# A graph network's edge products on eight cores: the first y from PSUM, v and u made twice, the first tile in pieces, other warm-up data, tiles 8 to 11 loaded singly

## The chip, the cores and the metric

The kernel runs on the 8 cores of one Trainium2 chip, as two dies of four cores. Every core runs the same program on its own data, and no core waits for another. The metric is device time in microseconds (us) of the slowest core.

## The reference: what is computed

`x` is (64, 128, 64), `adj` is (64, 128, 128); all of it is float32. Each core takes 8 of the 64 graphs.

```python
e_in = jnp.concatenate([innode, outnode], axis=-1)      # x[b, i] beside x[b, j], for all i, j
node2edge = jax.nn.relu(e_in @ W_e1 + b_e1)
edge2edge = jax.nn.relu(node2edge @ W_e2 + b_e2)
out = jnp.einsum('bij,bijh->bjh', adj, edge2edge)
out = jax.nn.relu(out @ W_n1 + b_n1)
out = jax.nn.relu(out @ W_n2 + b_n2)
out = jnp.concatenate([x, out], axis=-1) @ W_out + b_out
x = _layernorm(x + out, axis=-1)
```

## The kernel before

The first layer splits into two parts: `v` (one column per node i) and `u` (one column per node j, with the bias). For each node j of a graph, y(j) = relu(v + u[:, j]) is a 128x128 block (hidden by i). The second layer is z = W_e2 applied to y. The third step multiplies by `adj` and sums over i.

The work is cut into 128 tiles of 8 nodes j (16 tiles for each of the 8 graphs). Two tiles are a pair. On each engine the order is written out by hand:

- **TensorE (PE)** makes each tile's z in two halves of 4 nodes (L550): one float32 product of 128x512, which the trace shows as two records, each with a weight load (PEld) ahead of it. z lies in a ring of three tiles in PSUM, so the halves of tile t wait for `z_free` of tile t-3. Between the tiles PE also makes v and u of later graphs (L525) and the node layers.
- **GpSimd (POOL)** makes v + u for whole pairs (L289, 16 nodes at once) from pair 2 on, into a ring of five pairs, `y_ring`. **ScalarE (ACT)** puts the relu over it in place (L328), and also sums half of the products (L338).
- **VectorE (DVE)** makes max(z, -b) * adj with its sum (L463), called "edges" below. The tiles of adj come in through SP's DMA queue (L215 for the first eight tiles, 512 KB each; L233 for chunks of two tiles).

**The start** (tiles 0 to 3) goes otherwise, as there is nothing yet for POOL to be ahead with. PE runs 11 small bf16 products of zeros (L602), then v and u of graph 0 from the first packet (L514, L515, into `first_ps`, a part of the PSUM tensor `act_bank`), then 7 more products of zeros, then the z of tile 0. ACT copies v and u to SBUF (`first_vu`, L386) and reports `first_saved`. After that DVE (L431) and ACT (L310) share the 32 y of tiles 0 to 3: DVE has nodes 0, 1, 4, 5 of tiles 0 and 1 and all of tile 3, ACT the rest. DVE reads v in PSUM and u in SBUF. POOL waits for `first_saved` too and then starts on pair 2. DVE makes its edges only after its last y.

A semaphore counts each: `first_y_dve`, `first_y_act` for the first y, `y_sum` and `y_ready` for later pairs, `z_ready` for z halves.

Of the kernel before, what the change touches and what calls it, by code (L numbers as in the profile page):

```python
# [5 lines left out]
ALU = mybir.AluOpType  # L6
ACT = mybir.ActivationFunctionType
# [12 lines left out]
FIRST_TILES = 8  # L20
# [3 lines left out]
DVE_FIRST, ACT_FIRST = (0, 1, 4, 5), (2, 3, 6, 7)  # L24
LATE = 2
RELU_LEAD = (3, 4, 5, 6, 7, 7)
WARM_FIRST, WARM_NEXT = 11, 7
# [6 lines left out]
ACT_VU, ACT_ROWS = ((0, 3), (1, 7), (3, 3), (5, 3)), (1, 3)  # L34
PACK_CHUNK, X_CHUNK, NAT_CHUNK = 9, (11, 21, 36), (16, 32, 48, 56, 60)
# [6 lines left out]
def build_gnn(nc, x_ones, adj_t, adj_rows, adj_n, adj_first, pack, edge_pack, node_pack, out_pack, out):  # L42
# [11 lines left out]
    with ExitStack() as ctx:  # L54
# [46 lines left out]
        root_in = sb("root_in", [N, 1])  # L101
        zeros = sb("zeros", [H, 2 * N], BF16)
# [3 lines left out]
        first_ps = act_bank[:, 0:2 * N]  # L106
        first_sums = act_bank[:, 2 * N:4 * N].rearrange("p (s n) -> p s n", s=2)
        node_bank = ps("node_bank", [H, BANK])

# [12 lines left out]
        adj_in = [sem(f"adj_in_{s}") for s in range(A_RING)]  # L122
        vu_done = sem("vu_done")
# [88 lines left out]
        def _(sp):  # L212
# [31 lines left out]
            for t in range(FIRST_TILES):  # L244
                first_tile(t)
                if t == 5:
                    sp.dma_start(x_sb[:, 0:1], x_ones[:, 0:1]).then_inc(x0_in, DMA)
                    x_part(0)
            for c in range(FIRST_TILES // CHUNK, CHUNKS):
                adj_chunk(c)  # L250
                if c in X_CHUNK:
                    x_part(X_CHUNK.index(c) + 1)
                if c in NAT_CHUNK:
                    nat_part(NAT_CHUNK.index(c))
                if c == PACK_CHUNK:
# [47 lines left out]
        def _(act):  # L303
# [3 lines left out]
            def first_y(tile, nodes):  # L307
                for n in nodes:
                    j = tile * TJ + n
                    ins = nc.scalar.activation(y_ring[:, tile // 2, tile % 2 * TJ + n, :], first_vu[:, 0, :],  # L310
                                               ACT.Relu, bias=first_vu[:, 1, j:j + 1])
                    if n % HALF == HALF - 1:
                        ins.then_inc(first_y_act, 1)
# [75 lines left out]
            first_y(0, ACT_FIRST)  # L389
            first_y(1, ACT_FIRST)  # L390
            first_y(2, range(TJ))
# [30 lines left out]
        def _(dve):  # L422
# [4 lines left out]
            dve.wait_ge(first_saved, 1)  # L427
            for tile, nodes in ((0, DVE_FIRST), (1, DVE_FIRST), (3, range(TJ))):
                for n in nodes:
                    j = tile * TJ + n  # L430
                    ins = nc.vector.tensor_scalar(y_ring[:, tile // 2, tile % 2 * TJ + n, :], first_ps[:, 0:N],  # L431
                                                  first_vu[:, 1, j:j + 1], 0.0, ALU.add, ALU.max)
                    if n % HALF == HALF - 1 or n % HALF == 1 and nodes == DVE_FIRST:
                        ins.then_inc(first_y_dve, 1)
# [76 lines left out]
        def _(pe):  # L511
            def first_products():
                pe.wait_ge(first_pack_in, DMA)
                nc.tensor.matmul(first_ps[:, 0:N], w_v, first_x, start=True, stop=True)  # L514
                nc.tensor.matmul(first_ps[:, N:2 * N], w_u, first_x, start=True, stop=True).then_inc(vu_done, 1)  # L515

            def vu_products(part):
                lo, hi = PARTS[part]
                pe.wait_ge(x_in[part], DMA)
                if part == 1:  # L520
                    pe.wait_ge(rows_saved, 1)
                if part > 1:
# [12 lines left out]
            def z_half(tile, half):  # L535
                pair = tile // 2
                if tile < FIRST_Y:
                    if tile != 2:
                        pe.wait_ge(first_y_dve, 2 * min(tile, 2) + half + 1)
                    if tile != 3:  # L540
                        pe.wait_ge(first_y_act, 2 * tile + half + 1)
                elif half == 0 and tile % 2 == 0:
                    pe.wait_ge(y_ready, pair + 1 - FIRST_Y // 2)
# [5 lines left out]
                if tile < ALL - 1 or half == 0:  # L549
# [50 lines left out]
            def keep_busy(times):  # L600
                for _ in range(times):
                    nc.tensor.matmul(rows(z_ps[:, 0, 0:2, :]), zeros[:, 0:H], zeros[:], start=True, stop=True)  # L602

            pe.wait_ge(zeros_set, 1)
            keep_busy(WARM_FIRST)
            first_products()
            keep_busy(WARM_NEXT)
# [63 lines left out]
```

## Time and profile before

| | us |
|---|---|
| median of 3 runs | 276.26 (276.12 to 276.27) |
| the profiled execution | 276.15 |
| its span on the slowest cores, 5 and 7 | 274.3 |
| spans of the other cores | 273.5 to 273.9 |
| PE busy on core 5 | 267.8 (98%) |
| DVE, ACT, POOL busy on core 5 | 248.2, 238.8, 225.3 |

A span runs from a core's first instruction to its last; 1.85 us of the profiled execution's time lie outside it. Times in rows are counted from the start of the core's span. "Granted clock" is the share of PE's full clock that the chip let through; a PE that has not been raised yet to its upper level (2.4 GHz, from 1.2) still shows 1.00 there, and is told by the length of its records.

### The profile page before, as it was taken

What the parts mean: (1) busy time and instruction counts of PE and PEld (TensorE: products, weight loads), DVE (VectorE), ACT (ScalarE), POOL (GpSimd) and SP (SyncE); (2) the same over time, 40 slices, a digit from 0 to 9 for tenths busy, and PEclk for the clock granted to TensorE, in tenths of its full rate; (3) what the DMA queues carried; (4) which work ended last, traced back from release to release, by engine and by line L of the source; (5) the groups of instructions that cost most, each with busy time, mean ns of one, the idle gap of its engine ahead of it and who ended that gap; (6) DMA issues with size and microseconds to landing.
All of it is one profiled execution on the core that took longest, in us unless ns stands there. A gap on an engine that the chain in (4) does not pass through costs nothing.

```text
span 274.3 us, 3891 instructions; the slowest of 8 cores (273.5 to 274.3 us)
## 1 busy us (share of the span) xinstructions
PE 267.8 (98%) x616; PEld 123.6 (45%) x616; DVE 248.2 (90%) x1318; ACT 238.8 (87%) x917; POOL 225.3 (82%) x77
## 2 busy tenths in 40 slices
PE   8999999999999999999999999999999999999992
PEld 5444444444444445444444444544444444544451
DVE  3998999899799887988999978899999999999993
ACT  5999989888889877997988878799999999999992
POOL 3999999889698778787888969889999999999000
PEclk9988888888888888888888888999999999999996
DMA  6999999999999999999888676877999995000000
GB/s 163 315 307 352 336 342 333 346 330 352 327 326 363 339 333 285 307 297 300 254 266 274 229 258 204 270 238 265 297 283 293 303 309 204 0 11 1 2 0 10
DMA packets 12475, 68.78 MB, mean 251 GB/s; under 512 B 2395, under 2 KB 3746, under 8 KB 4770
## 3 DMA queue, kind: packets, MB, share of 16 engines
q1 hardware_dynamic: 12450, 68.53, 77.8%
q14 instruction: 20, 0.16, 0.2%
q8 instruction: 5, 0.08, 0.1%
HBM read 68.26 MB, written 0.26 MB: 250 GB/s over the span
## 4 chain that ended last, share of the span: by engine, by line
PE 96%; DVE 2%; issue 0%; ACT 0%
PE z_ps L550 89%; PE z_ps L602 1%; PE node_bank L525 1%; DVE z_ps L463 1%; DVE prod L463 1%; PE node_bank L580 1%; PE node_bank L588 1%; PE node_bank L584 1%; PE node_bank L597 1%; PE node_bank L560 1%; ACT node L368 0%; PE z_ps L597 0%; PE act_bank L588 0%; PE act_bank L584 0%; PE act_bank L514 0%
## 5 line engine op out<-in xcount | busy, mean ns | idle before, releaser
L550 PE MATMUL z_ps<-y_ring,edge_sb 128*128 128x512 f32 x510 | 250.8, 655 | 0.0
L289 POOL TENSOR_TENSOR y_ring<-vu 128x2048 f32<-128x2048 f32 x56 | 201.2, 3607 | 23.2 <-PE z_ps L550 23.2
L463 DVE SCALAR_TENSOR_TENSOR prod<-z_ps,neg_b_e,adj_wide 128x256 f32<-128x256 f32 x392 | 173.3, 480 | 16.9 <-PE z_ps L550 9.1
L550 PEld LDWEIGHTS z_ps<-y_ring,edge_sb 128*128 128x128 f32 x510 | 105.9, 209 | 132.0 <-issue 108.8
L338 ACT ACTIVATE prod<-prod 128x128 f32<-128x128 f32 x392 | 108.4, 334 | 22.8 <-DVE z_ps L463 18.6
L328 ACT ACTIVATE y_ring<-y_ring 128x2048 f32<-128x2048 f32 x62 | 118.9, 1918 | 1.0 <-POOL y_ring L289 0.7
L463 DVE SCALAR_TENSOR_TENSOR z_ps<-z_ps,neg_b_e,adj_wide 128x128 f32<-128x128 f32 x240 | 74.8, 354 | 0.0
L338 ACT ACTIVATION_READ_ACCUMULATOR prod<-prod 128x1 f32 x392 | 72.5, 193 | 0.0
L463 DVE DVE_READ_ACCUMULATOR z_ps<-z_ps,neg_b_e,adj_wide 128x1 f32 x240 | 33.8, 141 | 0.0
L463 DVE DVE_READ_ACCUMULATOR prod<-z_ps,neg_b_e,adj_wide 128x1 f32 x392 | 32.1, 82 | 0.0
L289 POOL TENSOR_TENSOR y_ring<-first_vu 128x2048 f32<-128x2048 f32 x6 | 21.4, 3608 | 4.5 <-ACT first_vu L386 4.5
L273 POOL TENSOR_TENSOR agg<-agg 128x48 f32<-128x48 f32 (+2 forms) x9 | 2.3, 259 | 13.7 <-ACT agg L344 13.6
L431 DVE TENSOR_SCALAR y_ring<-act_bank,first_vu 128x128 f32<-128x128 f32 x16 | 4.2, 344 | 3.9 <-ACT first_vu L386 3.9
L602 PE MATMUL z_ps<-zeros 128*128 128x256 bf16 x18 | 4.2, 420 | 1.1 <-DVE zeros L423 1.1
L310 ACT ACTIVATE y_ring<-first_vu 128x128 f32<-128x128 f32 x16 | 4.8, 387 | 0.0
L525 PEld LDWEIGHTS node_bank<-x_sb,first_pack 65*128 65x128 f32 x16 | 3.3, 215 | 2.5 <-issue 2.3
L525 PE MATMUL node_bank<-x_sb,first_pack 65*128 65x256 f32 (+1 forms) x16 | 4.3, 396 | 0.0
L377 ACT ACTIVATE squares<-node_bank 128x64 f32<-128x64 f32 x7 | 1.5, 219 | 3.2 <-PE node_bank L597 3.0
L368 ACT ACTIVATE node<-node_bank,node_sb 128x256 f32<-128x256 f32 (+1 forms) x8 | 3.8, 475 | 0.0
L560 PEld LDWEIGHTS node_bank<-out_sb,x_sb 65*128 65x128 f32 x14 | 2.6, 200 | 2.0 <-issue 2.0
L602 PEld LDWEIGHTS z_ps<-zeros 128*128 128x128 bf16 x18 | 2.5, 147 | 2.0 <-DVE zeros L423 1.1
L597 PE MATMUL node_bank<-node_sb,node 128*128 128x64 f32 x14 | 2.8, 284 | 0.0
(65 smaller groups left out, 45.9 us busy)
## 6 DMA issues: line engine op xcount, KB each, us to landing
adj_wide<-adj_t SPq DMA_DIRECT2D x40, 1024.0 KB, 6.9
adj_wide<-adj_rows SPq DMA_DIRECT2D x20, 1024.0 KB, 27.1
adj_wide<-adj_first SPq DMA_DIRECT2D x8, 512.0 KB, 9.9
adj_nat<-adj_n SPq DMA_DIRECT2D x3, 128.0 KB, 15.6
x_sb<-x_ones SPq DMA_DIRECT2D x3, 65.0 KB
out<-y_out SPq DMA_DIRECT2D x3, 64.0 KB, 6.1
node_sb<-node_pack SPq DMA_DIRECT2D x1, 161.0 KB, 27.1
adj_nat<-adj_n SPq DMA_DIRECT2D x2, 64.0 KB, 6.8
```

The costliest lines, as they stand in the source:

```text
L289: nc.gpsimd.tensor_tensor(y, each_v, each_u, ALU.add).then_inc(y_sum, 1)
L310: ins = nc.scalar.activation(y_ring[:, tile // 2, tile % 2 * TJ + n, :], first_vu[:, 0, :], ACT.Relu, bias=first_vu[:, 1, j:j + 1])
L328: nc.scalar.activation(slot, slot, ACT.Relu).then_inc(y_ready, 1)
L338: ins = nc.scalar.activation(p, p, ACT.Copy, accum_out=to)
L368: nc.scalar.activation(dst[:, 0:cols], node_ps(g)[:, 0:cols], ACT.Relu, bias=bias).then_inc(node_act, 1)
L431: ins = nc.vector.tensor_scalar(y_ring[:, tile // 2, tile % 2 * TJ + n, :], first_ps[:, 0:N], first_vu[:, 1, j:j + 1], 0.0, ALU.add, ALU.max)
L463: ins = nc.vector.scalar_tensor_tensor(out=prod[:, tile % P_RING, n:last + 1, :] if paired(tile, n) else e, in0=e, scalar=neg_b_e2[:], in1 ...
L525: ins = nc.tensor.matmul(node_bank[:, side * 2 * N:(side * 2 + hi - lo) * N], w, flat(x_sb[:, lo:hi]), start=True, stop=True)
L550: nc.tensor.matmul(rows(z), w_e2, rows(y), start=True, stop=True).then_inc(z_ready, 1)
L560: nc.tensor.matmul(dev_ps(g)[:, k * F:(k + 1) * F], x_sb[:, b, :], w_out_x, start=True, stop=False)
L597: mm = nc.tensor.matmul(dev_ps(g)[:, k * F:(k + 1) * F], node2[:, k * N:(k + 1) * N], w_out_h, start=False, stop=True)
L602: nc.tensor.matmul(rows(z_ps[:, 0, 0:2, :]), zeros[:, 0:H], zeros[:], start=True, stop=True)
```

## The change

Seven edits, all but the last two in the first 10 us of the program:

- **Warm-up**: 12 products of a constant bf16 1.0 ahead of v and u, with no wait; the wait for `zeros` and the 7 products behind v and u are gone.
- **v and u twice**: PE first makes v and only 6 columns of u into `act_bank` (`early_v`, `early_u`, reported by `early_done`), then all of v and u again, now into `node_bank`, for ACT's copy. The products of the next graphs in `node_bank` (`vu_products(0)`) wait for `first_saved`.
- **Who makes which y**: DVE makes y 0 to 5 from PSUM (v and u), and then y 6 to 11 and 24 to 31 from `first_vu` in SBUF (v and u). ACT makes y 12 to 23.
- **DVE starts** on `early_done` and waits for `first_saved` only ahead of y 6.
- **First tile in pieces**: four products of 2 nodes each, each waiting for its own two y, in place of two products of 4 nodes.
- **Tiles 8 to 11** are loaded as four DMAs of 512 KB, not two of 1024 KB.
- **The DMA of graph 0's x** (`x_sb[:, 0:1]`, 32.5 KB) goes from behind tile 5 to behind chunk 13.

```diff
-FIRST_TILES = 8
+FIRST_TILES = 12
-DVE_FIRST, ACT_FIRST = (0, 1, 4, 5), (2, 3, 6, 7)
+DVE_EARLY = 6
+DVE_FIRST = (0, 1, 2, 3, 4, 5, 6, 7, 8, 9, 10, 11, 24, 25, 26, 27, 28, 29, 30, 31)
+ACT_FIRST = (12, 13, 14, 15, 16, 17, 18, 19, 20, 21, 22, 23)
-WARM_FIRST, WARM_NEXT = 11, 7
+WARM = 12
...
-        first_ps = act_bank[:, 0:2 * N]
+        early_v, early_u = act_bank[:, 0:N], act_bank[:, N:N + DVE_EARLY]
...
+        first_ps = node_bank[:, 0:2 * N]
...
-            dve.wait_ge(first_saved, 1)
-            for tile, nodes in ((0, DVE_FIRST), (1, DVE_FIRST), (3, range(TJ))):
-                for n in nodes:
...
+            dve.wait_ge(early_done, 1)
+            for j in DVE_FIRST:
+                if j < DVE_EARLY:
+                    v, u = early_v, early_u[:, j:j + 1]
+                else:
+                    v, u = first_vu[:, 0, :], first_vu[:, 1, j:j + 1]
+                if j == DVE_EARLY:
+                    dve.wait_ge(first_saved, 1)
+                ins = nc.vector.tensor_scalar(first_y_of(j), v, u, 0.0, ALU.add, ALU.max)
+                if j % 2:
+                    ins.then_inc(first_y_dve, 1)
...
                 pe.wait_ge(first_pack_in, DMA)
+                nc.tensor.matmul(early_v, w_v, first_x, start=True, stop=True)
+                nc.tensor.matmul(early_u, w_u, first_x[:, 0:DVE_EARLY], start=True, stop=True).then_inc(early_done, 1)
                 nc.tensor.matmul(first_ps[:, 0:N], w_v, first_x, start=True, stop=True)
                 nc.tensor.matmul(first_ps[:, N:2 * N], w_u, first_x, start=True, stop=True).then_inc(vu_done, 1)
...
-                if tile < ALL - 1 or half == 0:
+                if tile == 0:
+                    for n in range(0, HALF, 2):
+                        pe.wait_ge(first_y_dve, (half * HALF + n) // 2 + 1)
+                        ins = nc.tensor.matmul(rows(z[:, n:n + 2]), w_e2, rows(y[:, n:n + 2]), start=True, stop=True)
+                    ins.then_inc(z_ready, 1)
+                elif tile < ALL - 1 or half == 0:
```

PE's queue at the start, before (each row one product; `x10` that many alike):

```order
L602 MATMUL z_ps<-zeros 128x256 [waits zeros_set]
L602 MATMUL z_ps<-zeros 128x256 x10
L514 MATMUL act_bank<-first_pack 128x128 [waits first_pack_in]
L515 MATMUL act_bank<-first_pack 128x128
L602 MATMUL z_ps<-zeros 128x256 x7
L550 MATMUL z_ps<-y_ring,edge_sb 128x512 [waits first_y_act,first_y_dve,edge_pack_in]
L550 MATMUL z_ps<-y_ring,edge_sb 128x512 [waits first_y_act,first_y_dve] x3
L550 MATMUL z_ps<-y_ring,edge_sb 128x512 [waits first_y_act] x2
L550 MATMUL z_ps<-y_ring,edge_sb 128x512 [waits z_free,first_y_dve] x2
L550 MATMUL z_ps<-y_ring,edge_sb 128x512 [waits z_free,y_ready]
```

and after the change:

```order
L622 MATMUL z_ps<-const-bfloat16-1.0 128x256 x12
L524 MATMUL act_bank<-first_pack 128x128 [waits first_pack_in]
L525 MATMUL act_bank<-first_pack 128x6
L526 MATMUL node_bank<-first_pack 128x128
L527 MATMUL node_bank<-first_pack 128x128
L567 MATMUL z_ps<-y_ring,edge_sb 128x256 [waits first_y_dve,edge_pack_in]
L567 MATMUL z_ps<-y_ring,edge_sb 128x256 [waits first_y_dve] x3
L570 MATMUL z_ps<-y_ring,edge_sb 128x512 [waits first_y_dve]
L570 MATMUL z_ps<-y_ring,edge_sb 128x512 [waits first_y_act] x3
L570 MATMUL z_ps<-y_ring,edge_sb 128x512 [waits z_free,first_y_dve] x2
L570 MATMUL z_ps<-y_ring,edge_sb 128x512 [waits z_free,y_ready]
```

The 7 products between v and u and the z are gone, four products on v and u stand there in place of two, and tile 0 is four pieces that wait for DVE alone.

DVE's queue from its first y to the edges of tile 0 and 1, before:

```order
L431 TENSOR_SCALAR y_ring<-act_bank,first_vu 128x128 [waits first_saved]
L431 TENSOR_SCALAR y_ring<-act_bank,first_vu 128x128 x15
L436 TENSOR_SCALAR neg_b_e<-edge_sb 128x1 [waits edge_pack_in]
L463 SCALAR_TENSOR_TENSOR prod,agg<-z_ps,neg_b_e,adj_wide 128x256 [waits z_ready,tile_in_0,neg_b_set]
L463 SCALAR_TENSOR_TENSOR prod,agg<-z_ps,neg_b_e,adj_wide 128x256
L463 SCALAR_TENSOR_TENSOR prod,agg<-z_ps,neg_b_e,adj_wide 128x256 [waits z_ready]
```

and after the change:

```order
L442 TENSOR_SCALAR y_ring<-act_bank 128x128 [waits early_done]
L442 TENSOR_SCALAR y_ring<-act_bank 128x128 x5
L442 TENSOR_SCALAR y_ring<-first_vu 128x128 [waits first_saved]
L442 TENSOR_SCALAR y_ring<-first_vu 128x128 x13
L446 TENSOR_SCALAR neg_b_e<-edge_sb 128x1 [waits edge_pack_in]
L473 SCALAR_TENSOR_TENSOR prod,agg<-z_ps,neg_b_e,adj_wide 128x256 [waits z_ready,tile_in_0,neg_b_set]
L473 SCALAR_TENSOR_TENSOR prod,agg<-z_ps,neg_b_e,adj_wide 128x256
L473 SCALAR_TENSOR_TENSOR prod,agg<-z_ps,neg_b_e,adj_wide 128x256 [waits z_ready]
```

DVE has 20 y in place of 16; six of them read `act_bank` (PSUM) alone, 14 read `first_vu` (SBUF) alone, and the edges still stand behind all of them.

ACT's queue from its copy of v and u to its first sums, before:

```order
L386 ACTIVATE first_vu<-act_bank 128x256 [waits vu_done]
L310 ACTIVATE y_ring<-first_vu 128x128 [waits first_saved]
L310 ACTIVATE y_ring<-first_vu 128x128 x15
L328 ACTIVATE y_ring<-y_ring 128x2048 [waits y_sum] x2
L338 ACTIVATE prod,act_bank<-prod 128x128 [waits z_free]
```

and after the change:

```order
L395 ACTIVATE first_vu<-node_bank 128x256 [waits vu_done]
L320 ACTIVATE y_ring<-first_vu 128x128 [waits first_saved]
L320 ACTIVATE y_ring<-first_vu 128x128 x11
L337 ACTIVATE y_ring<-y_ring 128x2048 [waits y_sum] x2
L347 ACTIVATE prod,act_bank<-prod 128x128 [waits z_free]
```

The copy reads `node_bank`, and four of ACT's y are gone ahead of its first relu on a pair.

## Rows read from the trace of the kernel before

**Rows 1.** The page, chain of work that ended last: share of the span by engine.
```profile
PE 96%; DVE 2%; issue 0%; ACT 0%
```

**Rows 2.** Spans and mean granted clock of three of the eight cores.
```profile
core 4: 273.7 us, clock 0.883
core 5: 274.3 us, clock 0.880
...
core 7: 274.3 us, clock 0.880
```

**Rows 3.** Timeline, core 5, first 14 us: start, length, engine, line, operation [idle before].
```profile
0.84 0.17 DVE L423 MEMSET zeros<- 128x128 uint32 x1 [0.84 <-PEq L664]
...
1.06 2.53 PE L602 MATMUL z_ps<-zeros 128*128 128x256 bf16 x11 [1.06 <-DVE zeros L423]
...
3.38 0.63 PE L514 MATMUL act_bank<-first_pack 65*128 65x128 f32 x2
3.60 0.55 PEld L515 LDWEIGHTS act_bank<-first_pack 65*128 65x128 f32 x2
3.81 0.64 PE L515 MATMUL act_bank<-first_pack 65*128 65x128 f32 x2
...
4.23 1.70 PE L602 MATMUL z_ps<-zeros 128*128 128x256 bf16 x7
4.48 0.38 ACT L386 ACTIVATE first_vu<-act_bank 128x256 f32<-128x256 f32 x1 [2.25 <-PE act_bank L515]
4.89 4.79 ACT L310 ACTIVATE y_ring<-first_vu 128x128 f32<-128x128 f32 x16
4.90 4.22 DVE L431 TENSOR_SCALAR y_ring<-act_bank,first_vu 128x128 f32<-128x128 f32 x16 [3.88 <-ACT first_vu L386]
4.94 17.88 POOL L289 TENSOR_TENSOR y_ring<-first_vu 128x2048 f32<-128x2048 f32 x5 [4.49 <-ACT first_vu L386]
...
9.04 0.14 DVE L436 TENSOR_SCALAR neg_b_e<-edge_sb 128x1 f32<-128x1 f32 x1
...
9.21 0.48 DVE L463 SCALAR_TENSOR_TENSOR prod<-z_ps,neg_b_e,adj_wide 128x256 f32<-128x256 f32 x1
...
9.59 1.90 ACT L328 ACTIVATE y_ring<-y_ring 128x2048 f32<-128x2048 f32 x1
...
13.49 0.22 PEld L550 LDWEIGHTS z_ps<-y_ring,edge_sb 128*128 128x128 f32 x1 [0.30 <-issue]
```

**Rows 4.** Timeline, core 5, PEld alone (weight loads), around the first z matmuls.
```profile
5.70 0.50 PEld L550 LDWEIGHTS z_ps<-y_ring,edge_sb 128*128 128x128 f32 x2 [0.25 <-issue]
6.54 0.19 PEld L550 LDWEIGHTS z_ps<-y_ring,edge_sb 128*128 128x128 f32 x1 [0.35 <-DVE y_ring L431]
6.97 0.19 PEld L550 LDWEIGHTS z_ps<-y_ring,edge_sb 128*128 128x128 f32 x1 [0.24 <-issue]
...
7.83 0.19 PEld L550 LDWEIGHTS z_ps<-y_ring,edge_sb 128*128 128x128 f32 x1 [0.24 <-issue]
```

**Rows 5.** Timeline of core 4, the same weight loads.
```profile
5.66 0.30 PEld L550 LDWEIGHTS z_ps<-y_ring,edge_sb 128*128 128x128 f32 x2 [0.78 <-issue]
...
6.25 0.19 PEld L550 LDWEIGHTS z_ps<-y_ring,edge_sb 128*128 128x128 f32 x1 [0.29 <-DVE y_ring L431]
6.63 0.19 PEld L550 LDWEIGHTS z_ps<-y_ring,edge_sb 128*128 128x128 f32 x1 [0.19 <-issue]
```

**Rows 6.** Half and whole us windows, core 5: PE busy, granted clock, DMA share, GB/s.
```profile
10.50:11.00 0.50, 0.50 (x3) 0.89 0.95 238
...
172.00:173.00 1.00, 1.00 (x4) 0.82 0.92 369
```

**Rows 7.** Line 431 alone, duration ns min/median/max, first and last start.
```profile
L431 DVE TENSOR_SCALAR y_ring<-act_bank,first_vu x16: 340/340/349, 4.9 to 8.8; 128x128 f32<-128x128 f32 x16
```

**Rows 8.** Line 215 alone (first eight adj tiles), time from issue to landing.
```profile
DMA to landing us min/median/max: 6.2/10.2/13.3
```

**Rows 9.** Timeline, core 5, DVE alone, where it first waits for PE.
```profile
26.31 0.48 DVE L463 SCALAR_TENSOR_TENSOR prod<-z_ps,neg_b_e,adj_wide 128x256 f32<-128x256 f32 x1 [0.86 <-PE z_ps L550]
```

More of the change, by code:

```diff
@@ L34 @@
 ACT_VU, ACT_ROWS = ((0, 3), (1, 7), (3, 3), (5, 3)), (1, 3)
+X0_CHUNK = 13
 PACK_CHUNK, X_CHUNK, NAT_CHUNK = 9, (11, 21, 36), (16, 32, 48, 56, 60)
@@ L101, in build_gnn @@
         root_in = sb("root_in", [N, 1])
+        ones = nc.const_aps.tensor(1.0, [H, 2 * N], BF16)
         zeros = sb("zeros", [H, 2 * N], BF16)
@@ L122, in build_gnn @@
         adj_in = [sem(f"adj_in_{s}") for s in range(A_RING)]
+        early_done = sem("early_done")
         vu_done = sem("vu_done")
@@ L204, in u_of, with first_y_of @@
             return vu[:, (b - 1) // 2, 1, (b - 1) % 2, :] if b else first_vu[:, 1, :]
+        def first_y_of(j):
+            return y_ring[:, j // (2 * TJ), j % (2 * TJ), :]
         def flat(a):
@@ L246, in _ @@
                 if t == 5:
-                    sp.dma_start(x_sb[:, 0:1], x_ones[:, 0:1]).then_inc(x0_in, DMA)
                     x_part(0)
@@ L254, in _ @@
                     nat_part(NAT_CHUNK.index(c))
+                if c == X0_CHUNK:
+                    sp.dma_start(x_sb[:, 0:1], x_ones[:, 0:1]).then_inc(x0_in, DMA)
                 if c == PACK_CHUNK:
@@ L305, in _, with first_y @@
             nc.scalar.activation(root_in[:], root_in[:], ACT.Sqrt)
-            def first_y(tile, nodes):
-                for n in nodes:
[L309 to L312, printed above, removed]
+            def first_y():
+                for j in ACT_FIRST:
+                    ins = nc.scalar.activation(first_y_of(j), first_vu[:, 0, :], ACT.Relu, bias=first_vu[:, 1, j:j + 1])
+                    if j % HALF == HALF - 1:
                         ins.then_inc(first_y_act, 1)
@@ L388, in _ @@
             act.wait_ge(first_saved, 1)
-            first_y(0, ACT_FIRST)
-            first_y(1, ACT_FIRST)
-            first_y(2, range(TJ))
+            first_y()
             relu_y(FIRST_Y // 2)
@@ L425, in _ @@
             nc.vector.memset(quarter_eps[:], 0.25 * LN_EPS).then_inc(eps_set, 1)
-            dve.wait_ge(first_saved, 1)
-            for tile, nodes in ((0, DVE_FIRST), (1, DVE_FIRST), (3, range(TJ))):
[L429 to L434, printed above, removed]
+            dve.wait_ge(early_done, 1)
[9 more added lines that the diff above has]
+                    ins.then_inc(first_y_dve, 1)
             dve.wait_ge(edge_pack_in, DMA)
@@ L519, in vu_products @@
                 pe.wait_ge(x_in[part], DMA)
+                if part == 0:
+                    pe.wait_ge(first_saved, 1)
                 if part == 1:
@@ L536, in z_half @@
                 pair = tile // 2
[L537 to L542, printed above, removed]
+                if tile and tile < FIRST_Y:
+                    last = tile * TJ + half * HALF + HALF - 1
+                    if last in DVE_FIRST:
+                        pe.wait_ge(first_y_dve, (DVE_FIRST.index(last) + 1) // 2)
+                    else:
+                        pe.wait_ge(first_y_act, (ACT_FIRST.index(last) + 1) // HALF)
+                elif tile and half == 0 and tile % 2 == 0:
                     pe.wait_ge(y_ready, pair + 1 - FIRST_Y // 2)
@@ L601, in keep_busy @@
                 for _ in range(times):
-                    nc.tensor.matmul(rows(z_ps[:, 0, 0:2, :]), zeros[:, 0:H], zeros[:], start=True, stop=True)
-            pe.wait_ge(zeros_set, 1)
-            keep_busy(WARM_FIRST)
+                    nc.tensor.matmul(rows(z_ps[:, 0, 0:2, :]), ones[:, 0:H], ones, start=True, stop=True)
+            keep_busy(WARM)
             first_products()
-            keep_busy(WARM_NEXT)
             pe.wait_ge(edge_pack_in, DMA)
```

## The prediction

> **What bounds the kernel now.** I read the chain of work that ended last first: 96% of the span is PE [rows 1]. So PE sets the end, and from its first z product on the timeline shows it without a gap until the last tile. A change of the first 10 us can then only move the time at which PE starts that row of products, or open a hole in it later.
>
> Second, the spans against the weight loads (PEld) at the start. A load of the next record starts as the current record starts, so loads date the records. On core 5 loads lie at 6.54, 6.97 and, two records on, 7.83 [rows 4]: a record of a half takes 0.43 us, a half 0.86, and tile 1's first half starts at 7.83. Its first record of tile 0 went from 5.95 (the second load of the two that take 0.50 from 5.70) to 6.54, so 0.59 long: PE was still at its lower level, 1.2 GHz, where such a record takes 0.85 (L514's two records of 128 columns go from 3.38 to 3.81, so 0.213 each [rows 3], times 4 for 512 columns), and rose at about 6.29 (0.34 us slow and 0.25 fast make one record). On core 4 it had risen earlier, and the load that lies at 6.97 on core 5 lies at 6.63 [rows 5]. The spans follow: 273.7 on core 4, 274.3 on cores 5 and 7 [rows 2]. What is lost at the start is lost at the end, in full. The time is that of cores 5 and 7.
>
> Third, the granted clock: on core 5 it falls to 0.81 of full speed at about 10.7 and is back at about 172.9 [rows 6]. If that stretch begins earlier with an earlier start, the shift passes through it whole.
>
> **The change part by part**, on core 5.
>
> *Warm-up.* 11 products from 1.06 at 0.213 end at 3.40. Twelve without the wait for `zeros` start about when DVE does its first work, at 0.84, or up to 0.1 earlier, and end at 3.3 to 3.4. The v product stays at 3.38 [rows 3]; between 0.1 gained and 0.1 lost I take nothing. The packet had landed by then, or the load would have waited.
>
> *Six columns of u.* Today u's first record starts at 3.81, its second so at 4.02, ACT starts at 4.48, and DVE at 4.90 behind ACT's copy [rows 3]. Six columns stream in next to nothing, but each record has its load, and these follow each other at no less than about 0.21 (two in 0.55, overlapping, at 3.60): second record at about 4.05, result 0.25 later, as ACT's 4.48 is 0.25 behind the end of u's streaming at 4.23. So DVE starts at 4.33, 0.57 earlier. Its 16 y took 4.22 with the last 0.34 long [rows 3, 7], so one each 0.26: y 1 is done at 4.93, y 3 at 5.45, y 5 at 5.96.
>
> *v and u again.* Four records from about 4.27 end at 5.12, where u's streaming ends at 4.23 today: ACT's copy, and with it `first_saved`, comes 0.89 later, at 5.78. In PE's queue this stands ahead of the z of tile 0. PE gets to z at 5.12, its load adds up to 0.25 there: first piece between 5.12 and 5.37, I take 5.26. Who is behind `first_saved`: y 6 on DVE, ACT's y, and POOL's first sum.
>
> *Pieces.* Between 5.26 and 6.29 PE does slow work worth 0.51 fast; today it has done 0.17 by 6.29. That is **0.34 us gained**, if the y are there: y 1 at 4.93 and y 3 at 5.45 are ahead of pieces at 5.26 and 6.11; then pieces at about 6.63 and 7.06 want y 5 (5.96) and y 7, and tile 1, at 7.49, wants y 11 with about 0.2 for the signal and the load. For core 4 the same count is bound by y 5: third piece 6.17, tile 1 at 7.03 against 6.63 + 0.86 = 7.49 today, 0.46 gained.
>
> *y 6 to 11 from SBUF.* No row shows this form. Above it lies the same operation from PSUM, 0.26 a piece; below it DVE's one-column operation, 0.14 (L436) [rows 3]. From 5.88 on: at 0.26 y 11 is done at 7.51 and tile 1 starts at 7.71, 0.12 gained; at 0.14 y 11 is done at 6.9 and hides wholly. I take 0.20, the middle, where y 11 (7.2) still hides; the gain stays 0.34. The Trainium skill, "VectorE: DVE Perf Modes", § The TRN2 errata, counts 120 cycles plus one per element for a PSUM source; at 128 elements and 0.96 GHz that is 258 ns, and the 0.26 here agrees. The same table makes an estimate of 127 ns for the SBUF form at two elements a cycle; with it the sum stays 0.34.
>
> *ACT and POOL, 0.89 later.* ACT has 12 y in place of 16 at 0.30 each (4.79 for 16), from 5.78 to about 9.5; y 23 is done then, and the last half of tile 2 starts at about 10.0. Its first relu of a pair follows at 9.5, today 9.59, if POOL's sum of 3.6 us (17.88 for five) is there: 5.82 + 3.6 = 9.4. It is done at 11.4; PE wants pair 2 two us later (load at 13.49 in tile 4 [rows 3]). This cover is 1.7 us after the change. Later pairs: POOL needs 3.6 a pair where PE at 0.81 takes 4.2, so the cover grows.
>
> *Edges.* DVE reaches them at 8.8 to 9.7, today 9.21. The first adj tile lands at 1.65 + 6.2 = 7.9 [rows 8]. They free the first half 0.9 later, at most 10.6; PE wants that place for tile 3 at about 11.0. Cover 0.4 at the worst.
>
> *DMAs.* Tiles 8 to 11 singly: two more issues of 0.6 us on SP, which has nothing urgent; half a chunk lands a little earlier for DVE. DVE waits for PE from 26.31 on [rows 9], so this is worth nothing on the path. The x of graph 0 is first read in graph 2: nothing.
>
> Sum: 276.15 - 0.34 = 275.8 against the profiled execution, which lies 0.11 under the median; against the median **275.9 us**. Its own range, 275.5 to 276.3, is made by the clock's rise, the place of the first piece and the y pace.
>
> **The rivals.**
>
> *POOL holds up DVE (slower).* Today DVE's y read v from PSUM while POOL's sum runs from 4.94, and 16 y came at an even 340 to 349 ns [rows 7]. After the change 14 y read SBUF alone, as POOL does. If an instruction of one shuts the other out of SBUF, y 6 (ready to go at 5.88) stands behind POOL's sum from 5.82 to 9.4. Then y 7 is done at 9.9, the last piece starts at 10.1, tile 1 at 10.6 against 7.83: 2.8 us lost, 279.0 us. If POOL gets in again between two y, its next two sums, which wait for nobody, go first too: to 5.82 + 10.8 = 16.6, 9.8 lost, 286 us. It decides as soon as y 7 is later than 7.3. Against it: DVE could be first in, as the two are 0.06 us apart, and hold POOL up by 14 x 0.2 = 2.8 at most, of which the cover takes 1.7. No row of this trace has a DVE operation that reads SBUF alone beside a sum of POOL, so nothing here speaks for or against. The rule is in the Trainium skill, "SBUF — State Buffer", § Who interferes with whom: a VectorE instruction in a 2-port mode and a GpSimd instruction exclude each other for their whole length, whoever is first; float32 `tensor_scalar` with source and target in SBUF is such a one. No run here shows it yet.
>
> *The clock rises early on all cores (faster).* Were cores 5 and 7 like core 4, the gain would be 0.6 of span and 0.46: 275.2. On core 4 the rise lies before 5.7, on core 5 at 6.29 today, and PE's work before them changes in kind. It can also rise later, at 0.5 us lost for each us.
>
> *The y pace does not change and the start is y-bound (no gain).* At 0.26 a y, core 5 gains 0.12 and core 4 loses 0.2 from a span that has 0.6 to spare: 276.15.
>
> **How the numbers follow.** Forecast 0.50, of which 0.05 beyond the 0.2% (0.55 us, about what a measurement of this kernel can tell from no change). POOL holding up DVE 0.30, of which 0.12 for repeated holds: two engines on the same data at the same time, with nothing in the trace against it, but a close race and short y. Clock early everywhere 0.11, faster. Even y pace 0.09, same. So faster 0.16, same 0.54, slower 0.30. The range leaves out the repeated holds and the tail below 275.3, and takes in the single hold: 275.3 to 279.2.
>
> **What would show it.** Right: DVE's first y at 4.3, first piece at 5.1 to 5.4, `first_saved` at 5.8, tile 1 starting at 7.0 to 7.5, no idle PE behind it, the spans of cores 5 and 7 shorter by 0.3 to 0.5. Wrong: y 6 or y 7 starting past 7, POOL's first sum longer than 3.61, PE waiting on DVE's y in tile 0 or 1; tile 3 waiting for `z_free`; the clock's rise behind 6.3; a stretch at 0.81 of another length than 162.2 us.

## The result, and the profile after

The change made the kernel **faster: 258.54 us** (median of 8 runs, 258.29 to 259.33) against 276.24 (8 runs), ratio 0.9364, 95% interval [0.9351, 0.9377]. Forecast were 275.9 and a range of 275.3 to 279.2. A few runs, of 285 us and more, had the cores of one die slowed, and ratios and counts here leave them out. The profiled execution took 257.44 us; its slowest core is core 4, and its views follow. From the page: the slices of PE and of its granted clock, the chain that ended last by engine, and two groups of instructions.

```profile
PE   8059999999999999999999999999999999999992
...
PEclk9858999999999999999999999999999999999998
...
PE 91%; DVE 7%; issue 1%; ACT 0%; ACTq 0%
...
L442 DVE TENSOR_SCALAR y_ring<-first_vu 128x128 f32<-128x128 f32 x14 | 12.4, 960 | 0.0
L567 PE MATMUL z_ps<-y_ring,edge_sb 128*128 128x256 f32 x8 | 2.9, 488 | 6.2 <-DVE y_ring L442 6.2
```

PE's second slice (6.4 to 12.8 us) is empty, the third is busy to 5 tenths at a clock of 5 tenths; before there was no such hole, and PE had 96% of the chain [rows 1]. DVE now has 7%: its fourteen y from `first_vu`, that is from SBUF, take 960 ns each on the mean, and PE waits 6.2 us for them inside tile 0. The timeline of core 4 shows how (start, length, engine, line, operation, idle before):

```profile
3.29 0.74 PE L524 MATMUL act_bank<-first_pack 65*128 65x128 f32 x2
...
4.29 1.67 DVE L442 TENSOR_SCALAR y_ring<-act_bank 128x128 f32<-128x128 f32 x6 [3.27 <-PE act_bank L525]
...
4.87 0.38 ACT L395 ACTIVATE first_vu<-node_bank 128x256 f32<-128x256 f32 x1 [2.64 <-PE node_bank L527]
5.03 0.30 PEld L567 LDWEIGHTS z_ps<-y_ring,edge_sb 128*128 128x128 f32 x2 [0.39 <-issue]
...
5.33 10.74 POOL L300 TENSOR_TENSOR y_ring<-first_vu 128x2048 f32<-128x2048 f32 x3 [4.89 <-ACT first_vu L395]
...
5.88 12.43 DVE L442 TENSOR_SCALAR y_ring<-first_vu 128x128 f32<-128x128 f32 x14
6.01 0.30 PEld L567 LDWEIGHTS z_ps<-y_ring,edge_sb 128*128 128x128 f32 x2 [0.23 <-DVE y_ring L442]
...
12.64 1.22 PE L567 MATMUL z_ps<-y_ring,edge_sb 128*128 128x256 f32 x2 [5.93 <-DVE y_ring L442]
...
16.79 0.50 PEld L570 LDWEIGHTS z_ps<-y_ring,edge_sb 128*128 128x128 f32 x2 [3.65 <-DVE y_ring L442]
...
18.40 0.48 DVE L473 SCALAR_TENSOR_TENSOR prod<-z_ps,neg_b_e,adj_wide 128x256 f32<-128x256 f32 x1
```

Up to `first_saved` all came in the order that was forecast, half a us earlier at the end (5.25 for 5.78). Then POOL's first sum starts at 5.33 and DVE's y 6 at 5.88; POOL's three sums run one behind the other until 16.07, and DVE gets one y through as each sum ends. PE loads for the third piece of tile 0 at 6.01, for the fourth at 12.64 and for tile 1 at 16.79. Line 442 alone, on core 4 (durations in ns min/median/max, and who waited for it, us and times):

```profile
L442 DVE TENSOR_SCALAR y_ring<-first_vu x14: 273/273/3645, 5.9 to 18.0; 128x128 f32<-128x128 f32 x14
...
  PE z_ps L567: 6.2, 2
...
  PE z_ps L570: 2.9, 1
```

Of fourteen, three are as long as their wait for the end of a sum of POOL (3.15, 3.65 and 3.64 us; a sum takes 3.61). The other eleven take 273 ns each and start 0.20 us apart, from 16.07 to 18.03. That alone would make the kernel slower. What made it faster is in the windows of core 4 (PE busy, granted clock, DMA share, GB/s):

```profile
20.00:21.00 1.00, 1.00 (x2) 0.50 0.97 348
21.00:22.00 1.00, 1.00 (x3) 0.87 1.06 344
100.00:110.00 10.00, 10.00 (x29) 1.00 1.01 313
172.00:173.00 1.00, 1.00 (x3) 1.00 0.92 303
```

At 100 and at 172 us the granted clock is 1.00, where it was 0.81 (core 5 of the kernel before, here) and 0.82 [rows 6]:

```profile
100.00:110.00 10.00, 10.00 (x27) 0.81 1.00 338
```

**The stretch of 162 us at 0.81 is gone**, on every core. What is left is the fall to 0.50 in the hole, which on core 4 lasts until 21 us; core 6 has its first load of 0.19 us (2.4 GHz) at 20.6, and so had nothing to fall from. The spans (core, span, mean granted clock):

```profile
core 4: 255.7 us, clock 0.975
...
core 6: 255.4 us, clock 0.994
```

The stretch comes or stays away for cores 0 and 1, 2 and 3, 4 and 5, 6 and 7 together, and it differs by the execution. Such two cores are called a pair below (not to be mixed up with a pair of tiles). On some chips the kernel before takes 247 us without it, elsewhere 276, as one pair with the stretch is enough for the full time.

### The profile page after: what moved, and what is told of

Same layout as the page of the kernel before. It is cut to its first block, busy times and chain, and to the rows that moved or that the text cites. A ratio compares the mean times of both kernels' runs of the same rounds, so it can differ in the third digit from the quotient of the medians.

```text
span 255.7 us, 3895 instructions; the slowest of 8 cores (255.1 to 255.7 us)
## 1 busy us (share of the span) xinstructions
PE 240.2 (94%) x618; PEld 113.7 (44%) x618; DVE 244.9 (96%) x1322; ACT 233.3 (91%) x913; POOL 224.1 (88%) x77
## 4 chain that ended last, share of the span: by engine, by line
PE 91%; DVE 7%; issue 1%; ACT 0%; ACTq 0%
PE z_ps L570 85%; DVE y_ring L442 5%; PE node_bank L539 1%; PE z_ps L622 1%; DVE z_ps L473 1%; DVE prod L473 1%; PE node_bank L617 1%; PE node_bank L604 1%; PE node_bank L608 1%; PE node_bank L600 1%; PE node_bank L580 1%; ACT squares L386 0%; DVE y_out L503 0%; PE act_bank L524 0%; PE act_bank L604 0%
## 5 line engine op out<-in xcount | busy, mean ns | idle before, releaser
L570 PE MATMUL z_ps<-y_ring,edge_sb 128*128 128x512 f32 x506 | 222.6, 598 | 2.9 <-DVE y_ring L442 2.9
L473 DVE SCALAR_TENSOR_TENSOR prod<-z_ps,neg_b_e,adj_wide 128x256 f32<-128x256 f32 x392 | 167.8, 477 | 2.4 <-issue 2.0
L570 PEld LDWEIGHTS z_ps<-y_ring,edge_sb 128*128 128x128 f32 x506 | 96.2, 192 | 117.9 <-issue 101.1
L337 ACT ACTIVATE y_ring<-y_ring 128x2048 f32<-128x2048 f32 x62 | 120.6, 1946 | 1.7 <-POOL y_ring L300 1.7
L347 ACT ACTIVATION_READ_ACCUMULATOR prod<-prod 128x1 f32 x392 | 80.6, 221 | 0.0
L442 DVE TENSOR_SCALAR y_ring<-first_vu 128x128 f32<-128x128 f32 x14 | 12.4, 960 | 0.0
L567 PE MATMUL z_ps<-y_ring,edge_sb 128*128 128x256 f32 x8 | 2.9, 488 | 6.2 <-DVE y_ring L442 6.2
L442 DVE TENSOR_SCALAR y_ring<-act_bank 128x128 f32<-128x128 f32 x6 | 1.7, 348 | 3.3 <-PE act_bank L525 3.3
L567 PEld LDWEIGHTS z_ps<-y_ring,edge_sb 128*128 128x128 f32 x8 | 1.4, 219 | 7.1 <-DVE y_ring L442 6.7
L328 ACT ACTIVATE vu<-node_bank 128x512 f32<-128x512 f32 (+1 forms) x4 | 2.1, 536 | 2.6 <-PE node_bank L539 2.6
L622 PE MATMUL z_ps<-const-bfloat16-1.0 128*128 128x256 bf16 x12 | 2.7, 414 | 0.8 <-PEq L682 0.8
```

The lines of the kernel that those rows point to most:

```text
L337: nc.scalar.activation(slot, slot, ACT.Relu).then_inc(y_ready, 1)
L347: ins = nc.scalar.activation(p, p, ACT.Copy, accum_out=to)
L442: ins = nc.vector.tensor_scalar(first_y_of(j), v, u, 0.0, ALU.add, ALU.max)
L473: ins = nc.vector.scalar_tensor_tensor(out=prod[:, tile % P_RING, n:last + 1, :] if paired(tile, n) else e, in0=e, scalar=neg_b_e2[:], in1 ...
L567: ins = nc.tensor.matmul(rows(z[:, n:n + 2]), w_e2, rows(y[:, n:n + 2]), start=True, stop=True)
L570: nc.tensor.matmul(rows(z), w_e2, rows(y), start=True, stop=True).then_inc(z_ready, 1)
```

## Experiments: the hole

The theory: DVE's y from SBUF and POOL's sums shut each other out, and this opens the hole. The rival: POOL's three sums, or the y behind them, are late for another reason. Four kernels ran on a chip where the kernel before takes 247.08 us (median of 19 runs), so that nothing but the hole shows. What keeps the stretch away could therefore not be told from these four, though their expectations ask for it too.

**e1**, the changed kernel with v from PSUM for every y of DVE:

```
-                    v, u = first_vu[:, 0, :], first_vu[:, 1, j:j + 1]
+                    v, u = early_v, first_vu[:, 1, j:j + 1]
```

> The changed kernel with one thing put back: DVE reads v from PSUM (early_v) for all 20 of its y, u for y 6 and later still from SBUF. All other edits stay. Theory A (DVE shut out of SBUF by POOL's sums makes the hole in PE's work, and the hole is what keeps the 0.81 stretch of the granted clock away): no y is held, tile 1 starts near 7.1 to 7.7, the granted clock falls to 0.81 at about 10.5 for about 162 us again, time 275.9 to 276.3. Rival B (the products of ones, or another of the edits, keeps the 0.81 stretch away, and the hole only costs time): no 0.81 stretch and no hole, 258.5 less about 9, so 247 to 251.

247.71 us, ratio 1.0032 [1.0002, 1.0062]. Line 442 of it on core 0, the fourteen y whose v now comes from PSUM:

```profile
L442 DVE TENSOR_SCALAR y_ring<-act_bank,first_vu x14: 340/340/342, 5.8 to 9.2; 128x128 f32<-128x128 f32 x14
```

No y is held, nobody waits for one, and the hole is gone, though POOL sums beside them all the time.

**e2**, the kernel before with v from SBUF:

```
-                    ins = nc.vector.tensor_scalar(y_ring[...], first_ps[:, 0:N],
+                    ins = nc.vector.tensor_scalar(y_ring[...], first_vu[:, 0, :],
```

> The kernel before with one edit alone: DVE's 16 first y read v from first_vu in SBUF in place of first_ps in PSUM. Theory A: DVE's y stand behind POOL's sums of 3.6 us each until three of them are done near 15.8, PE idles for most of 5 to 16, the 0.81 stretch is gone, time 256 to 262. Rival B: the same hole, but the 0.81 stretch stays, 276.2 plus about 9 to 11, so 285 to 287. Rival C (DVE is not held in this form, since its y start before POOL's first sum): 276 as before.

258.28 us, ratio 1.043 [1.0389, 1.0471]: **11.2 us for one operand**. Its timeline, core 4:

```profile
4.90 12.23 DVE L431 TENSOR_SCALAR y_ring<-first_vu 128x128 f32<-128x128 f32 x10 [3.88 <-ACT first_vu L386]
4.94 10.73 POOL L289 TENSOR_TENSOR y_ring<-first_vu 128x2048 f32<-128x2048 f32 x3 [4.50 <-ACT first_vu L386]
...
12.30 2.04 PE L550 MATMUL z_ps<-y_ring,edge_sb 128*128 128x512 f32 x2 [6.69 <-DVE y_ring L431]
...
16.02 1.22 PE L550 MATMUL z_ps<-y_ring,edge_sb 128*128 128x512 f32 x1 [1.67 <-DVE y_ring L431]
```

The same three sums back to back, z waiting 6.69 us for line 431 and again later. Line 431 alone, on the same core:

```profile
L431 DVE TENSOR_SCALAR y_ring<-first_vu x16: 273/274/3734, 4.9 to 18.0; 128x128 f32<-128x128 f32 x16
```

Here DVE's first y starts 0.04 ahead of POOL's first sum (4.90 against 4.94), and it is still the y that is held: 3.73 us, where the sum takes its usual 3.61. The two y behind it wait 3.6 us each, so POOL gets its next sum in between two y that stand ready one behind the other. The cause of the hole is settled: it comes with the operand. So is its size: 11.2 us here, and the same between the changed kernel and e1 below.

**e3**, the kernel before with its warm-up of ones (`ones` for `zeros` in `keep_busy`, without the wait):

> The kernel before with the warm-up products made of ones in place of zeros and without the wait for the zeros; nothing else. Theory A: 276.0 to 276.4, 0.81 stretch as before. Rival B (ones keep the stretch away): about 276.2 less 31 (162.2 us at 0.81 are 131.4 us of full clock), bounded by DVE, so 246 to 249.

247.04 us, ratio 1.0018 [0.9981, 1.0055]: no difference.

**e4**, the kernel before with `pe.wait_ge(y_sum, 3)` ahead of tile 0, a hole with no y held up (the lines are of core 7):

> The kernel before with one wait more: PE waits for POOL's third sum (near 15.7 us) ahead of tile 0. No y is held up by POOL here; DVE's y still come from PSUM. PE is idle from about 5.7 to 15.7. Theory A (a late start of the z products is enough, whatever causes it): no 0.81 stretch, 276.2 + 10 - 31 = 255, up to 259 where DVE becomes the bound. Rival D (it is the blocked DVE or POOL that matters, not PE): the 0.81 stretch stays and the time is 286.

259.13 us, ratio 1.0462 [1.042, 1.0504].

```profile
4.90 4.22 DVE L431 TENSOR_SCALAR y_ring<-act_bank,first_vu 128x128 f32<-128x128 f32 x16 [3.88 <-ACT first_vu L386]
...
15.78 3.75 PE L550 MATMUL z_ps<-y_ring,edge_sb 128*128 128x512 f32 x4 [10.30 <-POOL y_ring L289]
```

DVE's y take 4.22 us as in [rows 3], and the time lies within 0.9 us of e2: PE's pause costs about the same, whether or not a y is held.

## Experiments: the stretch at 0.81

On a second chip, where the kernel before takes 276.11 us (7 runs), the changed kernel and e1 ran together.

> The changed kernel itself, beside new runs of the kernel before on the same chip. In the last job the kernel before took 247.1 us, 29 less than in the comparison that is the result, so its 0.81 stretch must have been missing there. If the kernel before shows the stretch (276) on this chip: the changed kernel 258.3 to 259.3 with no such stretch. If it does not (247): the changed kernel still takes about 258.5, since it pays for the hole and has no stretch to lose, and is about 4.6% slower.

> The changed kernel with DVE's y all from v in PSUM, once more. Where the kernel before takes 276 with a stretch at 0.81: theory A (the hole in PE's work keeps the stretch away) 275.9 to 276.3 with the stretch; rival B (the ones or another edit does) 247 to 249 without it. Where the kernel before takes 247: 247.7 as in the last job, with DVE's edges starting at 9.7 in place of 9.2.

The changed kernel: 258.85 us, ratio 0.9374 [0.9358, 0.9391]. e1 (as e5): **247.63 us, ratio 0.8969 [0.8947, 0.899]**, so it beats both kernels. The account of the change is here: 276.11 - 28.5 (stretch away, rest of the change) + 11.2 (hole) = 258.85. In one of e1's four runs one pair of cores did have the stretch, and that run took 275.12 us; the ratio is of the other three. So the stretch stays away without the hole too, and something else in the change is enough. What? The edits were taken one by one on a third chip (before 276.12 us, 7 runs):

**e6**, e3 once more; **e9**, the kernel before with the changed loads alone (FIRST_TILES 12, `x0` with chunk 13); **e7**, e1 with zeros and the wait in the warm-up; **e8**, e1 with the loads as before.

> The kernel before with its warm-up products made of ones and no wait for the zeros, once more. In the last job the kernel before took 276.1 and the changed kernel without the hole 247.6, so one of its other edits keeps the stretch at 0.81 away. On a chip where the kernel before takes 276: if it is the ones, 247 here; if not, 276. Where the kernel before takes 247, 247 either way.

> The kernel before with the changed loads alone (tiles 8 to 11 as four DMAs of 512 KB, x of graph 0 behind chunk 13). On a chip where the kernel before takes 276: 247 if the loads keep the 0.81 stretch away, 276 if they do not; where it takes 247, 247 either way.

> The changed kernel with DVE's y from v in PSUM and, besides, its 12 warm-up products of zeros that wait for the zeros, as the kernel before has them. On a chip where the kernel before takes 276: if the ones keep the 0.81 stretch away, it is back here and the time is 276; if they do not, 247.6.

> The changed kernel with DVE's y from v in PSUM and with the loads of the kernel before: tiles 8 to 11 as two DMAs of 1024 KB, x of graph 0 behind tile 5. On a chip where the kernel before takes 276: 276 if the loads keep the 0.81 stretch away, 247.6 if they do not. The loads should not move anything else: DVE waits for PE from 26 us on in either form.

e6 took 275.93 us and e9 275.95, with the stretch in some pair in every run; e7 took 247.95 and e8 247.71, without it in any of their 32 pairs. Neither the ones nor the loads do it by themselves, and e1 needs neither.

**A new theory** came from the weight loads at the start. A load of a z record takes 0.19 us at 2.4 GHz and 0.34 at 1.2. In the kernel before every core is at 2.4 GHz by 6.6 us (cores 5 and 4 in [rows 4, 5]). In e5 seven of eight cores show loads of 0.34 beyond 8 us, and their first one of 0.19 at 8.5 to 9.9. PE's work ahead of z changed: a u product of six columns, whose two loads take 0.55 us, and no seven products behind v and u. The late clock theory: z products that are at 2.4 GHz from the start bring the stretch on; some us of them at 1.2 GHz keep it away. The rival: who makes which y, and the pieces. Four kernels on a fourth chip (before 276.3 us, 7 runs, stretch in all 28 pairs):

**e10**, the kernel before without `keep_busy(WARM_NEXT)`; **e11**, e1 with it put back; **e14**, the kernel before without any `keep_busy`; **e15**, e2 once more.

```
 e10:                                    e11:
             first_products()                        first_products()
-            keep_busy(WARM_NEXT)       +            keep_busy(7)
```

> The kernel before without the seven products of zeros behind first_products (keep_busy(WARM_NEXT)): TensorE is idle from 4.2 us until its first z product. The theory of the late clock: where that idle time puts the rise of TensorE's clock from 1.2 to 2.4 GHz behind 8 us, the 0.81 stretch of 162 us stays away; so on a chip where the kernel before takes 276 us, the pairs of cores whose z products start at 1.2 GHz take 245 us, and those that start at 2.4 GHz take 274 us: 247.0 to 248.5 if all are late, 276 if one pair is not. The rival, that the stretch is kept away by who makes which y and by the pieces of tile 0: 275.5 to 276.3, with the stretch in three quarters of the pairs of cores, wherever the clock rises. On a chip without the stretch both expect 247.0 to 248.3.

> The changed kernel with v from PSUM for all twenty y of VectorE, and seven products of ones put back behind first_products. The theory of the late clock: the clock rises at 4 to 6.5 us again, and the stretch is back in most pairs of cores: 275.3 to 276.3 where the kernel before takes 276. The rival (who makes which y, and the pieces): the stretch stays away, 247.3 to 248.5, with a clock that rises early all the same. On a chip without the stretch both expect 247 to 248.5.

> The kernel before with no warm-up at all (neither the eleven products nor the seven): TensorE's first work is v and u. The theory of the late clock: all z products of the first 4 us run at 1.2 GHz, the stretch stays away on every core: 247.0 to 249.5 where the kernel before takes 276. The rival: the stretch is there as before, 276 to 278. On a chip without the stretch both expect 247.5 to 249.5.

> The kernel before with v of VectorE's sixteen y from SBUF (first_vu) in place of PSUM, on a chip that shows the stretch: the hole in TensorE's work from 6.3 us on is that of the changed kernel. If a hole and a late clock keep the stretch away whatever the rest of the change is, 258 to 260 (ratio 0.934 to 0.942), with no pair of cores at 0.88. If the hole does not, 286 to 288. On a chip without the stretch 258.3 as once before.

**e10: 248.29 us, ratio 0.8986 [0.8971, 0.9001]**; one run of four, which the ratio leaves out, took 275.5 with one pair in the stretch. The weight loads of its core 2:

```profile
5.70 0.50 PEld L550 LDWEIGHTS z_ps<-y_ring,edge_sb 128*128 128x128 f32 x2 [1.56 <-issue]
...
9.28 0.34 PEld L550 LDWEIGHTS z_ps<-y_ring,edge_sb 128*128 128x128 f32 x1 [0.52 <-issue]
10.13 0.34 PEld L550 LDWEIGHTS z_ps<-y_ring,edge_sb 128*128 128x128 f32 x1 [0.52 <-issue]
10.72 0.19 PEld L550 LDWEIGHTS z_ps<-y_ring,edge_sb 128*128 128x128 f32 x1 [0.25 <-issue]
```

Every load up to the one at 10.13 is one of 1.2 GHz, and the one at 10.72 one of 2.4. **e14: 248.67 us, ratio 0.8998 [0.8985, 0.9012]**, no pair in 16. Both leave y, tile 0 and the DMAs as they were: the rival is not needed to keep the stretch away, and leaving out the seven products is enough (15 of 16 pairs in e10, all 16 in e14, which leaves out the eleven too). **e11** is the sharpest, since its cores differ within one execution. Its runs took 248.58, 274.94, 275.41 and 298.42 us (the last one of those left out). Most pairs were forecast to have the stretch; it came in 3 of the 12 pairs of the first three runs, so that forecast missed. The run of 275.41 is the profiled one; spans and clocks:

```profile
core 0: 244.3 us, clock 0.990
core 1: 246.6 us, clock 0.990
core 2: 273.6 us, clock 0.883
core 3: 273.6 us, clock 0.884
core 4: 273.4 us, clock 0.885
core 5: 273.2 us, clock 0.883
core 6: 246.6 us, clock 0.991
core 7: 244.3 us, clock 0.990
```

Weight loads of core 1, then of core 2:

```profile
4.79 1.43 PEld L622 LDWEIGHTS z_ps<-const-bfloat16-1.0 128*128 128x128 bf16 x7
6.28 3.11 PEld L567 LDWEIGHTS z_ps<-y_ring,edge_sb 128*128 128x128 f32 x8
...
10.26 0.19 PEld L570 LDWEIGHTS z_ps<-y_ring,edge_sb 128*128 128x128 f32 x1 [0.24 <-issue]
```

```profile
4.48 0.77 PEld L622 LDWEIGHTS z_ps<-const-bfloat16-1.0 128*128 128x128 bf16 x7
5.26 1.60 PEld L567 LDWEIGHTS z_ps<-y_ring,edge_sb 128*128 128x128 f32 x8
...
8.05 0.19 PEld L570 LDWEIGHTS z_ps<-y_ring,edge_sb 128*128 128x128 f32 x1 [0.24 <-issue]
```

Core 1 (and 6, alike) makes tile 0 in 3.11 us of loads, at 1.2 GHz; core 2 in 1.60. Cores 0, 2, 3, 4, 5 and 7 were early. Pairs 2 and 3, 4 and 5, early both, have the stretch; cores 0 and 7 were early too, but their partners 1 and 6 late, and none of the four has it. The two runs without a trace fit, as far as spans tell a late core (246.6 here) from an early one (244.3): of the fourteen cores without the stretch twelve have 246.5 to 246.8, and no two of one pair have the short span. By that count the seven products left the rise late on 14 of 24 cores, and the stretch came only in pairs without such a core. Windows of core 4, where it begins and ends:

```profile
10.00:10.50 0.50, 0.50 (x2) 1.00 1.08 360
10.50:11.00 0.50, 0.50 (x2) 0.83 0.79 238
11.00:12.00 1.00, 1.00 (x3) 0.81 1.05 279
171.00:172.00 1.00, 1.00 (x4) 0.96 0.97 287
172.00:173.00 1.00, 1.00 (x4) 1.00 0.92 360
```

It starts at 10.5 and ends at 171.2, near the times of [rows 6], with PE as busy as ever on both sides.

Over all traced executions without a hole on the chips that show the stretch: in the pairs whose two cores had both risen by 7.3 us (before 4, e6 4, e9 4, e11 2) it came in 9 of 14; in the pairs where a core rose behind 8 us (e5, e7, e8, e10, e14 4 each, e11 2) in 0 of 22. Over all runs of these kernels: before 69 of 84 pairs, e6 and e9 19 of 40, the late kernels 2 of 80; whether the clock had risen late in those two is not traced.

That is as far as it goes. An early rise is not enough (5 of the 14 pairs stayed without). No run sets the time of the rise by itself: it was moved by taking PE's first work away or changing it. That the rise decides, and not that work itself, is argued from e11's cores and these counts, and not shown.

**e15: 258.3 us, ratio 0.935 [0.9335, 0.9366]**, no pair in 16. One operand of DVE in the kernel before gives the changed kernel's ratio by itself, so a hole is enough too. Its core 1 (PE, PEld, DVE, ACT, POOL busy, clock, DMA share, GB/s):

```profile
10.00:12.00 2.00, 0.00 (x0) 0.00 (x0) 2.00 (x1) 1.47 (x1) 2.00 (x1) 0.50 1.02 356
...
18.00:20.00 2.00, 2.00 (x4) 0.87 (x3) 1.97 (x12) 0.63 (x4) 0.00 (x0) 0.50 0.92 330
...
22.00:24.00 2.00, 2.00 (x6) 0.81 (x6) 2.00 (x13) 1.34 (x3) 2.00 (x1) 1.00 1.03 352
```

The clock reads 0.50 from the hole to beyond 20 us. The changed kernel needs this second way. In its profiled execution both cores of the pairs 0 and 1, 2 and 3, 4 and 5 had risen by 4.3 us and made their first z at 2.4 GHz, as this load of core 0 shows (two in 0.30):

```profile
4.76 0.30 PEld L567 LDWEIGHTS z_ps<-y_ring,edge_sb 128*128 128x128 f32 x2 [0.41 <-issue]
```

No late rise kept the stretch away there; the hole stood in its place. Whether it is the low clock or the pause that does it was the question of the last runs: **e16**, e15 with TensorE multiplying zeros in the hole (60 products ahead of z, 28 between the halves of tile 0), and **e17**, e1 without any warm-up.

> e15_y_sbuf_again, but TensorE multiplies zeros in the hole (60 more products ahead of the first z, 28 between its two halves), so that its clock does not fall and z restarts at 2.4 GHz at about 16 us. The theory of the late clock: z products at full rate from their start bring the 0.81 stretch back in most pairs of cores: 286 to 288.5 where the kernel before takes 276. The rival, that a pause of some 10 us between the start of VectorE, ScalarE and GpSimd and that of z is what keeps it away, whatever the clock: 256 to 258.5. Without the stretch on the chip both expect 256 to 258.5.

> The changed kernel with v from PSUM for all of VectorE's y, and without any warm-up. The theory of the late clock: z runs at 1.2 GHz for its first 4 us on all eight cores, so no pair shows the stretch in any run: 247.5 to 249, every run, against 276 of the kernel before. If other things set off the stretch, some runs take 275 to 276 with a pair at 0.88. On a chip without the stretch 247.5 to 249.

> e16_hole_filled once more, for a chip that shows the stretch. The theory of the late clock: 285 to 288.5 where the kernel before takes 276. The rival, that the hole keeps the stretch away whatever the clock: 256 to 258.5, no pair at 0.88. Without the stretch on the chip both expect 256.5 to 257.5 once more.

> e17_best_cold once more, for a chip that shows the stretch. The theory of the late clock: 247.5 to 248.5 in every run, no pair at 0.88, ratio 0.895 to 0.90. If other things set off the stretch: some runs at 275 to 276.

Both times the chip was one where the kernel before takes 247 us (247.04 and 247.29), so **the question stays open**: e16 took 257.1 us (ratio 1.0408 [1.0383, 1.0433]), e18, the same, 256.64 (1.0381 [1.0342, 1.042]), which tells only what the clock adds to the hole: +9.4 to +10.1 us with the clock up, +11.2 with it down (e2). e17 took 247.69 (1.0022 [1.0007, 1.0038]) and e19 247.74 (1.0025 [1.0001, 1.0049]). Leaving the warm-up out costs e1 nothing there (its own ratio was 1.0032); that it keeps the stretch away on the other chips was seen on e14, not on this kernel.

## Why the prediction was wrong

- **Third reading, the granted clock.** This is the step that failed: "if that stretch begins earlier with an earlier start, the shift passes through it whole". It took the stretch as given and moved its start. But it comes or stays away with what PE does in the first 10 us, and the change took it away: 276.11 for the kernel before and 247.63 for e5 on one chip, 28.5 us. No rival had it. That the kernel came out faster, as the forecast of 0.3 us has it, is luck: the gain comes from this and from nothing that the sum holds.
- **POOL holds up DVE, repeated holds.** This rival happened, and at 0.12 it was held too low; the forecast and its range took the side that it does not. It is the second step that failed: with the stretch in place it would have given some 287 us (an estimate, 276.1 + 11.2), outside the range as well. Its place and size were near: third sum at its end at 16.6 forecast, 16.07 measured; 9.8 us lost, 9.4 to 10.1 measured with the clock kept up (e16, e18), and 11.2 with the clock fallen to 0.50, a term that the rival left out. DVE being first in was the argument against; POOL was first, by 0.55 us on core 4 (5.33 against 5.88), where the clock had risen early, by 0.07 on a late core (5.70 against 5.77 on core 5 of e1, where it does no harm), and in c1 all eight cores had the hole. It would not have helped to be first by so little: in e2 DVE's first y starts 0.04 ahead of the sum and is held all the same. By the Trainium skill, "SBUF — State Buffer", § Who interferes with whom, such a `tensor_scalar` and a GpSimd instruction exclude each other whole; by that rule the trace agrees, 3645 ns for a y of 273, and e1 shows the other side of it, 340 with v in PSUM.
- **y 6 to 11 from SBUF, 0.20 a piece.** Right for a y that nobody holds: eleven of them start 0.20 apart, (18.03 - 16.07) / 10. The estimate of 0.127 that stands beside it in the prediction is too short. What was wrong is that nobody would hold them; with the three that were held the mean length is 0.96. The even y pace rival (0.26) did not happen.
- **Warm-up, Six columns, v and u again.** Near, on core 4: v at 3.29 (forecast 3.38), DVE's first y at 4.29 (4.33), the first piece at 5.03 (5.26), `first_saved` at 5.25 (5.78), as this core's clock rose before 4.4. The rival that the clock rises early everywhere half happened, on seven of the eight cores of that execution; its gain is not seen behind the hole. On core 5 of e1, whose clock had not, ACT's copy runs from 5.24 to 5.62.
- **Pieces, gain 0.34.** Not seen: in e1, without the hole, the kernel is no faster than before: 0.6 us slower, by an interval that starts at 1.0002. The rise that was assumed at 6.29 lies behind 8 us on half or more of the cores ("it can also rise later, at 0.5 us lost for each us" was in the text; it got no chance of its own). The profiled execution of e1 shows what that costs: the four cores that rose by 4.3 have spans of 244.3 to 244.6, the four that rose behind 8 us 245.2 to 245.8.
- **ACT and POOL later, Edges, DMAs.** No wait of PE beyond the hole is in the trace; in e1 DVE reaches the edges at 9.57 on core 5, inside 8.8 to 9.7. e9 has the loads alone at 275.95, where the kernel before takes 276.12.

With what e1 and e5 measured, the sum comes out: 276.15, -28.5 for the stretch and the rest without the hole, +11.2 for the hole, 258.9.

## What to carry to other kernels

For operations like these (float32 `tensor_scalar` of 128x128 beside GpSimd's sums of 128x2048) it decides whether v is read from PSUM or from SBUF: from PSUM VectorE runs beside GpSimd, from SBUF one instruction at a time behind it. Before taking v from an SBUF copy, look at what GpSimd runs then. A stretch of lowered clock in a profile is not a fixed part of every version: a change of the first 10 us made it come or stay away here. Ask what goes before it, look at several cores and executions, and try a start that leaves the warm-up away. The lowest median here is e1's (247.63 us where the kernel before takes 276.11), and the one-line form of its gain is e10, the kernel before without its second warm-up (248.29 for 276.3). Each still had the stretch in one run of four; e14, without any warm-up, in none of four (248.67).

## What the runs showed of the hardware

- The lowered clock, 0.81, comes by pairs of cores (0 and 1 up to 6 and 7), starts at 10.3 to 11.1 us, a few us behind the first z products, and ends after 160.6 to 162.8 us (18 cores of the kernel before, e6, e9 and e11) while PE goes on as busy as before. By the Trainium skill, "TensorE: Matmul & The Clock Gate", § Seeing it yourself, a limit of 13/16 takes a whole die once three of its cores run dense products, and holds while the load lasts; the level agrees (0.81), but in e11 two cores of each die had it and two had not, and it was let go under full load.
- It differs by chip, each of which was measured on one occasion: with the kernel before it was in 69 of 84 pairs on three chips, and in none of 76 on the chip of e1 to e4. On the chip of e18 and e19 one pair had it once (273.0 and 272.3 us at 0.88).
- A warm-up can cost more than it saves: without it the first 3 to 6 us of z run at half rate (e14, 248.67 us, where the kernel before without the stretch takes 247.08 on another chip), and on the chips with the stretch the kernel is 27.6 us faster (276.3 to 248.67).
